# Preparing the first 512 tokens of the feed-forward part beside the end of attention

### Which function is being tuned?

```python
x  = _layernorm(x + attention(layernorm(x) * gamma + beta, w_qkv))      # causal, 16 heads
h  = _silu(_tlin(x, w1, s1)) * _tlin(x, w2, s2)                         # 256 -> 1024
h  = gelu(_tlin(h, h1, h1s), exact)                                     # 1024 -> 1024
h  = gelu(_tlin(h, h2, h2s), exact)
out = _layernorm(x + _tlin(h, w3, s3))                                  # 1024 -> 256
# _tlin(x, w, s) = (x @ w.T) * s
```

### What was edited?

Statistics of the first 512 tokens (`x1_stat`) are placed in the last attention block after the weights' test. Their square root and normalisation (`x1_std`) stand ahead of the last two products, and transposes and split (`x1_turn`) behind the last block's output. The feed-forward part starts with the gated layer. The saved normalised copy of these tokens is made by VectorE at its start. The five loads of scales move from the feed-forward part's start to the last block, ahead of the chunks for the weights' test. The first hidden weight is loaded in two halves by columns, each with a semaphore. ScalarE gets one Silu of a column that nothing reads, at the feed-forward part's start.

```diff
                 self.ops.append(("av", s - 1))
             self.ops += after.get(s, []) + units[half:] + last.get(s, [])
             if (B, t) == (NB - 1, 4):
-                self.ops.append(("test",))
-        self.ops += [("av", len(STEPS) - 2), ("av", len(STEPS) - 1), ("acc_copy", NB - 1), ("acc", NB - 1),
-                     ("out", NB - 1)]
+                self.ops += [("test",), ("x1_stat",)]
+        self.ops += [("x1_std",), ("av", len(STEPS) - 2), ("av", len(STEPS) - 1), ("acc_copy", NB - 1),
+                     ("acc", NB - 1), ("out", NB - 1), ("x1_turn",)]
         self.relays()
         self.count()
...
             if op[0] == "av":
                 width = (QB - offset(*STEPS[op[1]])) / QB
                 now = max(now, ended[op[1]]) + 854 * width + 290
-            if op[0] == "norm":
+            if op[0] in ("norm", "x1_turn"):
                 for f in range(EC):
-                    n = take(("norm", op[1], f))
+                    n = take(op + (f,))
                     now += 440
                     by_scalar(n, now + 195, 730)
             if op[0] in LENGTHS:
...
         x1T = QX[:, 2:4, :, :].rearrange("p a f q -> p a f q")
         early_load = [ctx.enter_context(nc.semaphore(f"early_load{n}")) for n in range(3)]
         low_bits = sb("low_bits", [1, 1], int32)
+        scales = sb("scales", [P, 4, FC])
+        w3_scale = sb("w3_scale", [P, E])
+        x1_mean = sb("x1_mean", [P, TI, 2])
+        x1_rstd = sb("x1_rstd", [P, TI, 1])
         banks = [ctx.enter_context(nc.psum_tensor(f"bank{i}", [P, 512], fp32)) for i in range(8)]
         attend(nc, x, gamma, beta, wqk, wv, xres, ident, eps, KB, QX, banks, (w1, w2, h1w, h2w, w3), low_bits,
-               tuple(zip(early, (w1, w2, w3), early_load)))
+               tuple(zip(early, (w1, w2, w3), early_load)), x1T, x1_mean, x1_rstd,
+               (s1, s2, h1s, h2s, s3), scales, w3_scale)
...
                     load_weights(B // NJ + 1)
             sp.wait_ge(v_ready, NU)
             sp.wait_ge(qk_ready, qk_count(NB - 1))
+            for v, scale in enumerate(ff_scales[0:4]):
+                sp.dma_start(scales[:, v, :], scale).then_inc(scale_load, 16)
+            sp.dma_start(w3_scale[:, :], ff_scales[4].rearrange("(o e) -> o e", o=1).broadcast_to([P, E]))\
+              .then_inc(scale_load, 16)
             for n, chunk in enumerate(weight_chunks()):
                 if n == 0:
                     sp.dma_start(ored, chunk).then_inc(first_chunk, 16)
...
                    .then_inc(direct_copied, 1)
                 act.activation(whole[:, :], ring_bank("direct", B, k)[:, :], ACT.Copy, scale=pick[:, side:side + 1])\
                    .then_inc(direct_copied, 1)
+
+            def std_x1():
+                act.wait_ge(x1_stat, 2 * TI)
+                act.activation(std[:, 0, :, :], x1_mean[:, :, 1:2], ACT.Sqrt, bias=eps[:, :]).then_inc(x1_std, 1)
+
+            def copy_x1T():
+                for f in range(EC):
+                    act.wait_ge(x1t_ready, f + 1)
+                    act.activation(x1T[:, 0, f, :], ring_bank("x1_turn", f)[:, :], ACT.Copy).then_inc(x1t_hi, 1)
 
             def copy_xnt(c):
                 for f in range(EC):
...
             def invert_sums(B):
                 dve.wait_ge(sums_done, B + 1)
                 dve.reciprocal(recip[:, :, :, :], sums[:, :, :, D:VW]).then_inc(recip_done, 1)
+
+            def x1_statistics():
+                dve.wait_ge(res_done, NB - NJ + 1)
+                for i in range(TI):
+                    dve.bn_stats(stats[:, i, :], xres[:, i, :]).then_inc(x1_stat, 1)
+                dve.wait_ge(x1_stat, TI)
+                for i in range(TI):
+                    dve.bn_aggr(x1_mean[:, i, :], stats[:, i, :]).then_inc(x1_stat, 1)
+
+            def x1_normalise():
+                dve.wait_ge(x1_std, 1)
+                dve.reciprocal(x1_rstd[:, :, :], std[:, 0, :, :]).then_inc(x1_inverse, 1)
+                dve.wait_ge(x1_inverse, 1)
+                for i in range(TI):
+                    dve.tensor_scalar(xn_one[:, i, :], xres[:, i, :], x1_mean[:, i, 0:1], x1_rstd[:, i, :],
+                                      ALU.subtract, ALU.mult).then_inc(x1_done, 1)
+
+            def x1T_low():
+                for f in range(EC):
+                    dve.wait_ge(x1t_hi, f + 1)
+                    dve.tensor_tensor(x1T[:, 1, f, :], ring_bank("x1_turn", f)[:, :], x1T[:, 0, f, :].bitcast(fp32),
+                                      ALU.subtract).then_inc(x1t_lo, 1)
 
             def test_weights():
 
...
                                          V[:, v_tile(B, tile), GH * (B // NJ % 2) + h, :],
                                          PR[:, s % NPB, h, at:at + QB - q], start=(t == 0), stop=(t == steps_of(B) - 1))
                 last.then_inc(av_done, 1)
+
+            def transpose_x1():
+                pe.wait_ge(x1_done, TI)
+                for f in range(EC):
+                    ring_free("x1_turn", f)
+                    for i in range(TI):
+                        last = pe.transpose(ring_bank("x1_turn", f)[:, P * i:P * (i + 1)],
+                                            xn_one[:, i, P * f:P * (f + 1)], ident[:, :])
+                    last.then_inc(x1t_ready, 1)
 
             def transpose_acc(B):
                 ring_free("acc", B)
...
 
             @block.sync
             def _(sp):
-                for v, s in enumerate((s1, s2, h1s, h2s)):
-                    sp.dma_start(s_sb[:, v, :], s).then_inc(s_load, 16)
-                sp.dma_start(s3_sb[:, :], s3.rearrange("(o e) -> o e", o=1).broadcast_to([P, E])).then_inc(s_load, 16)
                 for T in range(NB - 1):
                     sp.wait_ge(o_done, T + 1)
                     sp.dma_start(out_v[T, :, :, :], y[:, :, :]).then_inc(stored, 16)
...
             @block.gpsimd
             def _(pool):
 
-                for dst, w, loaded in ((h1_sb, h1w, h_load[0]), (h2_sb, h2w, h_load[1])):
-                    pool.dma_start(dst[:, :, :], w.rearrange("(c p) f -> p c f", p=P)).then_inc(loaded, 16)
+                for dst, w, f, loaded in ((h1_sb, h1w, slice(0, FF // 2), h_load[0]),
+                                          (h1_sb, h1w, slice(FF // 2, FF), h_load[1]), (h2_sb, h2w, slice(0, FF), h_load[2])):
+                    pool.dma_start(dst[:, :, f], w.rearrange("(c p) f -> p c f", p=P)[:, :, f]).then_inc(loaded, 16)
 
             @block.scalar
             def _(act):
                 def std_x1(T):
-                    act.wait_ge(x1_stat, NS * (T + 1))
+                    act.wait_ge(x1_stat, NS * T)
                     act.activation(std[:, :, :], mv[:, :, 1:2], ACT.Sqrt, bias=eps[:, :]).then_inc(x1_std, 1)
 
                 def std_y(T):
...
                     if u >= NTMP:
                         act.wait_ge(parts_done, u - NTMP + 1)
 
-                std_x1(0)
-                copy_x1T(0)
-                act.wait_ge(s_load, 16 * 5)
+                act.activation(table[:, :], eps[:, :], ACT.Silu).then_inc(tabled, 1)
                 for T in range(NB):
                     for o in range(FC):
                         act.wait_ge(glu_ready, FC * T + o + 1)
...
                 def x1_statistics(T):
                     for i in range(TI):
                         dve.bn_stats(stats[:, i, :], tokens(T)[i]).then_inc(x1_stat, 1)
-                    dve.wait_ge(x1_stat, NS * T + TI)
+                    dve.wait_ge(x1_stat, NS * (T - 1) + TI)
...
                     dve.tensor_scalar(y[:, i, :], y[:, i, :], ymv[:, i, 0:1], yrstd[:, i, :],
                                       ALU.subtract, ALU.mult).then_inc(o_done, 1)
 
-                x1_statistics(0)
-                x1_normalise(0)
-                x1T_low(0)
-                dve.wait_ge(s_load, 16 * 5)
+                for i in range(TI):
+                    own = tokens(0)[i]
+                    dve.tensor_scalar(own, own, x1_mean[:, i, 0:1], x1_rstd0[:, i, :], ALU.subtract, ALU.mult)\
+                       .then_inc(x1_kept, 1)
...
             @block.tensor
             def _(pe):
                 def transpose_x1(T):
-                    pe.wait_ge(x1_done, TI * (T + 1))
+                    pe.wait_ge(x1_done, TI * T)
                     for f in range(EC):
                         for i in range(TI):
                             last = pe.transpose(TB[f][:, P * i:P * (i + 1)], y[:, i, P * f:P * (f + 1)], ident[:, :])
                         last.then_inc(x1t_ready, 1)
 
-                transpose_x1(0)
                 for loaded in early_load:
                     pe.wait_ge(loaded, 16)
                 for T in range(NB):
...
                             pe.wait_ge(glu_done, FC * T + o - 2)
                         for w, at in ((w1_sb, 0), (w2_sb, 1)):
                             for c in range(EC):
-                                if o == 0 and at == 0:
-                                    pe.wait_ge(x1t_lo, EC * T + c + 1)
+                                if T > 0 and o == 0 and at == 0:
```

(52 more changed lines are left out.)

### What does the profiler show before the change?

One profiled execution on the slowest core, in us unless ns is written; L12 is line 12 of the kernel. 1 busy time (PEld: TensorE's weight loads), 2 busy tenths in 40 slices (PEclk: granted clock), 3 DMA queues, 4 the chain that ended last, 5 costly groups with the idle time before them and its releaser, 6 DMA issues. The chain is left out here.

```text
span 2327.6 us, 40091 instructions
## 1 busy us (share of the span) xinstructions
PE 2293.5 (99%) x15394; PEld 1408.4 (61%) x15394; DVE 1736.7 (75%) x3755; ACT 1598.4 (69%) x3019; POOL 204.3 (9%) x236
## 2 busy tenths in 40 slices
PE   8999999999999999999999999999899999999998
PEld 4555555555555455555554555554588888888887
DVE  8899998988889887888978889895335444554543
ACT  4677887888989887889878888999523322332332
POOL 3211101011000101000010210001000000000000
PEclk9999999999999999999999999999899999999999
DMA  3110001100000200000021000205400000000000
GB/s 100 28 28 17 4 19 42 35 19 20 19 19 1 57 24 15 20 19 19 1 56 29 22 9 17 74 1 200 147 1 10 1 10 10 10 1 10 10 1 19
DMA packets 38994, 66.47 MB, mean 29 GB/s; under 512 B 9360, under 2 KB 19472, under 8 KB 37392
## 3 DMA queue, kind: packets, MB, share of 16 engines
q1 hardware_dynamic: 35136, 52.35, 8.2%
q0 software_dynamic: 3664, 11.53, 1.6%
HBM read 28.20 MB, written 4.19 MB: 14 GB/s over the span
## 5 line engine op out<-in xcount | busy, mean ns | idle before, releaser
L689 ACT ACTIVATE PR<-bank 128x512 f32<-128x512 f32 (+1 forms) x2176 | 1096.6, 592 | 83.1 <-PE bank L983 74.7
L778 DVE TENSOR_REDUCE pm<-bank 128x1 f32<-128x512 f32 x1493 | 954.4, 683 | 154.0 <-PE bank L957 135.3
L1000 PE MATMUL bank<-PR,V 128*17 128x512 f32 (+3 forms) x4608 | 553.4, 562 | 1.2 <-ACT PR L689 0.9
L1355 PE MATMUL bank<-e_hid,e_h_sb 128*128 128x512 f32 x2048 | 477.7, 395 | 0.0
L978 PE MATMUL bank<-MR,ones 64*128 64x512 f32 (+3 forms) x2304 | 464.3, 384 | 2.5 <-ACT qk_sb L657 0.9
L1355 PEld LDWEIGHTS bank<-e_hid,e_h_sb 128*128 128x128 f32 x2048 | 385.2, 188 | 91.2
L1173 ACT ACTIVATE e_tmp<-bank,e_s_sb 128x512 f32<-128x512 f32 x128 | 88.2, 689 | 341.7 <-PE bank L1355 341.4
L978 PEld LDWEIGHTS bank<-MR,ones 64*128 64x128 f32 x2304 | 236.7, 185 | 75.3 <-ACT PR L689 34.9
L781 DVE CUSTOM_DVE_ANT_0 bank<-bank,below 128x256 f32<-128x256 f32 (+3 forms) x512 | 237.1, 520 | 27.1 <-PE bank L957 25.3
L1296 DVE CAST e_hid<-e_tmp 128x512 fp32r<-128x512 f32 x128 | 54.4, 425 | 258.4 <-ACT e_tmp L1173 258.4
L957 PE MATMUL bank<-KA,QX 64*128 64x512 f32 (+2 forms) x992 | 242.0, 442 | 2.0 <-DVE pm L778 0.4
(11 more groups left out here) (121 smaller groups left out, 1750.8 us busy)
## 6 DMA issues: line engine op xcount, KB each, us to landing
xnT<-in_h_dram SPq DMA_DIRECT2D x8, 1024.0 KB, 5.1
e_h_sb<-in_h_dram POOLq DMA_DIRECT2D x2, 4096.0 KB, 20.0
KA<-qk_hi SPq DMA_DIRECT2D x88, 64.0 KB, 2.3
KA<-qk_lo SPq DMA_DIRECT2D x88, 64.0 KB, 2.2
QX<-qk_hi SPq DMA_DIRECT2D x80, 64.0 KB, 2.3
QX<-qk_lo SPq DMA_DIRECT2D x80, 64.0 KB, 2.3
xres<-in_x_dram SPq DMA_DIRECT2D x8, 512.0 KB, 7.9
out_dram<-e_y SPq DMA_DIRECT2D x7, 512.0 KB, 2.9
```

The costliest lines, as they stand in the source:

```text
L689: act.activation(PR[:, s % NPB, h, off:QB], ring_bank("score", s, h)[:, off:QB], ACT.Exp).then_inc(exp_done, 1)
L778: dve.reduce_max(pm[:, B % 2, i, a, p, 1 + c:2 + c], bank[:, :], AX.X).then_inc(mx_done, 1)
L1000: last = pe.matmul(ACC[32 * h:32 * h + VW, q:QB], V[:, v_tile(B, tile), GH * (B // NJ % 2) + h, :], PR[:, s % NPB, h, at:at + QB - q], sta ...
L1355: last = pe.matmul(RING[(4 + n) % NR][:, :], w[:, c, P * o:P * (o + 1)], hid[:, (T + layer) % 2, part, c, :], start=(c == 0 and part == 0) ...
```

### What were the times without the change?

| What | Value |
|---|---|
| median of 3 runs | 2329.83 us |
| the profiled execution's own time | 2329.17 us |
| its span in the trace | 2327.6 us |
| PE busy | 2293.5 us (99%) |
| DVE busy | 1736.7 us (75%) |
| ACT busy | 1598.4 us (69%) |
| mean granted TensorE clock, of full speed | 0.994 |
| L1337, gated layer, 512 matmuls | 119.6 us busy |
| L1355, hidden layers, 2048 matmuls | 477.7 us busy |

### Faster or slower?

Change in run time: -0.24%.

The changed kernel takes 2324.33 us (median of 15 runs, 2322.63 to 2326.28) against 2329.78 us before (15 runs beside them, 2328.11 to 2331.21): 5.45 us less, ratio 0.9976 (95% interval 0.9969 to 0.9982). In a second series it was 2324.13 against 2329.77 us, ratio 0.9976 (0.9967 to 0.9985). The profiled execution took 2324.33 us, its span is 2322.8 us.

The account below looks back on a forecast made before the run. The prediction took the serial chain TensorE waits for at the hand-over as the bound: first matmul 5.1 us earlier, less 0.3 us for the clock, 4.8 us gained, so 2325.0 us, range 2323.2 to 2326.8.

Parts of the forecast that it names:

- The chain comes off TensorE's wait: Hand-over from attention to feed-forward: preparation of the first 512 tokens moves beside attention's tail, first matmul 5.1 us earlier.
- Attention's own chain slips by 0.1 us, as the root's table load fits ScalarE's idle time: Last attention block: 1.28 us table load goes into ScalarE's 1.57 us idle before L698; slip perhaps 0.1 us.
- VectorE becomes the last engine at 1649.2 us, and the first matmul follows at 1651.0: Hand-over: VectorE ends at about 1649.2, later than POOL; with the same 1.78 us the first matmul starts about 1651.0.
- The bound used for transposes and split: Hand-over: 3.32 us from first transpose to the second low part's end, a bound, as measured at the low clock.
- the 1.78 us taken over from POOL's end in the kernel before: Hand-over: barrier and branch between the last engine's end and the feed-forward part's start, assumed unchanged at 1.78 us.
- The clock takes 0.3 us back: Start of feed-forward: the clock's return may come up to 2.6 us later, costing 1.3 us, or sooner; 0.3 us taken off.
- No wait for the halved weight, and scale loads, table preload and saved normalisation off the path: Feed-forward: first hidden weight lands in 15.3 us, its layer starts at least 15 us after the first matmul; no wait.
- TensorE hardly pauses afterwards, so the end moves as the start does: Feed-forward part: from the first real matmul at 1656.15 us TensorE hardly pauses, so the end moves as that start does.
- The rival that TensorE's clock is the gain: Hand-over, rival in the experiments: TensorE waits less and keeps its clock, giving most of 5.4 us; no chance given.

### Why was the prediction right, and where two of its steps missed?

The kernel became 5.45 us faster (2329.78 to 2324.33 us, ratio 0.9976, interval 0.9969 to 0.9982). The main cause is that the preparation of the first 512 tokens no longer stands in series between attention's last residual add and the first gated matmul. That stretch shrank from 8.27 to 2.44 us, by 5.8 us, and repeated as 8.27 and 2.43 us in a second pair of traces (of the kernel before and the changed one, once more). The prediction said 2325.0 us (4.8 us less), on this mechanism.

- **The chain comes off TensorE's wait: right.** With normalisation, transposes and split put back behind the branch, the stretch was 6.23 us. So the early statistics, root and reciprocal give 2.0 us and the other three steps 3.8 us; by estimate nearer 2.4 and 3.4 us, as a DMA issue beside the put-back normalisation made it 0.4 us longer. That kernel took 2329.16 us against 2330.13 us, only 1.0 us less (interval 3.7 us less to 0.5 us more): of 2.4 us gained up to the hidden layers it lost 1.5 us to slower passes there.
- **Attention's own chain slips by 0.1 us, as the root's table load fits ScalarE's idle time: right, and there was no slip.** The copy of the sums started at 1644.21 us, against 1644.26 before. The load took 1.28 us. The Trainium skill, ScalarE: Activation LUTs, section What ACT_TABLE_LOAD costs, states 1283 ns, with which this trace agrees, and about 1380 ns of drain with it, which does not show here: the last exponent ended at 1642.63 and the root began at 1643.95 us.
- **VectorE becomes the last engine at 1649.2 us, and the first matmul follows at 1651.0: the mechanism was right, the term too small by 0.8 us.** The transposes started at 1645.93 us, as forecast, and VectorE ended at 1648.54 us. The bound used for transposes and split came from the old trace at the lower clock, where the transposes took 1.97 us; beside attention's tail the clock was at its upper level and they took 1.09 us. The first matmul started at 1650.20 us, 1.66 us behind VectorE's end, not the 1.78 us taken over from POOL's end in the kernel before.
- **The clock takes 0.3 us back: wrong in sign.** It gave 0.3 us: the first gated layer took 16.38 us against 16.69 (16.22 against 16.91 in the second pair). The clock was low for the layer's first 3.4 us (3.1 in the second trace), against 4.0 us of it before (4.6). With twelve idle transposes more (of the identity, read by nobody) ahead of the branch in the changed kernel it did not fall there, and the layer took 14.80 us, so 1.6 us are still paid to it.
- **No wait for the halved weight, and scale loads, table preload and saved normalisation off the path: right.** The first half landed 8.5 us after its issue, and its layer began 16.4 us after the first matmul. Put alone into the kernel before, the early scale loads, the halved weight and the preload brought nothing (2329.84 against 2330.13 us, ratio 0.9998, interval 0.9989 to 1.0008). But the third DMA issue isn't free where the normalisation is in series: one of its instructions beside it took 808 in place of 408 ns, and the stretch was 0.39 us longer.
- **TensorE hardly pauses afterwards, so the end moves as the start does: this step failed.** TensorE doesn't pause, but its pace differs. The hidden layers began 6.27 us earlier, and from there to the end the changed kernel took 1.4 us longer (654.8 to 656.2 us; 655.0 to 656.1 in the second pair): six of the eight passes of hidden layers took 59.5 us before and none after, all 59.7. Both counts repeated in a second trace. So 1.1 to 1.4 us are given back. That the forecast came out so near is in part luck: this miss and the two gains counted too small (0.8 us of hand-over, 0.6 us of clock) cancel in the first pair of traces, whose spans differ by 4.8 us, as forecast. In the second pair they differ by 5.6 us.

The rival that TensorE's clock is the gain falls. With TensorE kept busy in the kernel before by 41 transposes of the identity that nobody reads, its real transposes and first gated layer ran at the upper level (14.86 us), yet the stretch to the first gated matmul stayed at 8.12 us. The hidden layers began 2.0 us nearer to the residual add, and 6.15 us nearer with the change. The time was 1.9 us lower (2328.25 against 2330.13 us), not clear of noise: the interval reaches to 0.5 us slower.

What sets the pace of the hidden layers stays open, but it needs no moved chain: with the side parts alone (early scale loads, halved weight, preload, and the changes of code and tensor places that go with them) none of eight passes was fast, in one trace. The steps from one matmul's start to the next bear it out: with the side parts none was over 236 ns in five traces, moved chain or not; without them, in three traces, 36 or more of the 255 steps of every pass took 237 to 241 ns. Which of these parts does it isn't shown. The place of the tensors alone doesn't settle a pass: the kernel before with 41 idle transposes more has the same tensors, and one fast pass of eight in place of six. Other alignments of code or data were not tried.

### What carries over to other kernels?

A stage that prepares data for the next part pays by its full length only while it stands in series behind the last release. Cost each link at the clock it will run at in its new place, and ask which engine will then be the last at the barrier. Check behind the hand-over too, pass by pass: a back-to-back stream of matmuls can run some 0.4% slower without any wait, and over eight passes that was a fifth to a quarter of this gain. Parts of a change that no engine waits for can bring it; run them alone, and read the passes as well as the time.

### What did the runs show of the hardware?

- Two paces for the same 256 back-to-back matmuls of 512 columns: 59.5 and 59.7 us, both at a granted clock of 1.00. The slower one occurs with two different rhythms: from one matmul's start to the next mostly 229 to 230 and 237 to 238 ns in the kernel before, and 230 to 236 ns in the changed one.
- A normalisation on VectorE (128x256, fp32, one input from SBUF and a scalar per row) takes 408 ns, and 780 to 808 ns at worst while POOL issues a DMA. Four in a row went from 1.38 to 1.75 us. The statistics under the first issues were not slowed: 1.41 us with the side parts alone, as before. By the Trainium skill, SBUF — State Buffer, section SBUF: two separate sides, VectorE in a two-port mode and GpSimd lock a shared pair of ports, and whoever comes second waits for the whole instruction. One instruction of the four about 0.4 us longer fits such a wait; that the normalisation runs in that mode, no run here shows.
- From the last engine's end to the next part's first instruction it took 1.46 to 1.48 us in three traces where VectorE was last, and 1.77 to 1.79 us in five where POOL was.
- The clock can fall long after TensorE's idle time began: in the changed kernel TensorE idled from 1647.0 to 1650.2 us at the upper level, and the lower one came as it started again (in the second trace 0.35 us ahead of that). So the cost fell on the gated layer.
